# A causal attention whose value and output projections are multiplied into one matrix on the chip

## What was changed

In the first stage TensorE transposes Wv and bv and multiplies them by Wo; ScalarE writes the product Wv Wo over Wv, and VectorE adds bv Wo to bo. Since the softmax's rows sum to one after the division, the weighted values are then already the block's output, and one VectorE instruction divides and adds to XU. The transposes, copies and products with Wo per tile go; the copy of the projected values out of PSUM moves from VectorE (with bias) to ScalarE (without). The load of Wo moves ahead, into the first stage's loads. The nominal length of attention a goes from 62 to 54 and the step between tiles from 2 to 1.3, which also shifts the merged order.

```diff
-FIRST_LOADS, LATER_LOADS = 19, 13
+FIRST_LOADS, LATER_LOADS = 20, 12
-        OUT_B, LATENTS, ATT_A = ("out_b", (), 10.5), ("latents", (), 24.0), ("att_a", (), 62.0)
+        OUT_B, LATENTS, ATT_A = ("out_b", (), 10.5), ("latents", (), 24.0), ("att_a", (), 54.0)
 # TensorE, attention a
+                def fold():
+                    for mb in range(KC):
+                        for ib in range(KC):
+                            at = (KC * mb + ib) * P
+                            tr(PS[:, 2, at:at + P], WV[:, ib, mb * P:(mb + 1) * P], IDF[:, :])
+                    for mb in range(KC):
+                        last = tr(PS[:, 3, mb * P:(mb + 1) * P], BV[:, mb * P:(mb + 1) * P], IDF[:, :])
+                    last.then_inc(fold_psum, 1)
+                    pe.wait_ge(fold_ready, 2)
+                    for ib in range(KC):
+                        for mb in range(KC):
+                            at = (KC * mb + ib) * P
+                            mm(PS[:, 4, ib * C:(ib + 1) * C], WVT[:, at:at + P], WO[:, mb, :],
+                               start=(mb == 0), stop=(mb == KC - 1))
+                    for mb in range(KC):
+                        last = mm(PS[:, 3, 256:512], BVT[:, mb * P:(mb + 1) * P], WO[:, mb, :],
+                                  start=(mb == 0), stop=(mb == KC - 1))
+                    last.then_inc(fold_psum, 1)
...
                     for qt in range(NT):
-                        yield t0 + (42 + 2 * qt) * kf
+                        yield t0 + (42 + 1.3 * qt) * kf
...
                         if qt >= 2:
-                            pe.wait_ge(ya_ready, qt - 1)
+                            pe.wait_ge(o_added, qt - 1)
...
-                        out_rows(qt, YA, WO, B7)
-                        yield t0 + (45.2 + 2 * qt) * kf
-                        out_product(qt, WO, B7)
...
-                yield from side_by_side(values(), outputs())
+                yield from values()
 # ScalarE, attention a
+                    ac.activation(WVT, PS[:, 2, :], ACT.Copy).then_inc(fold_ready, 1)
+                    ac.activation(BVT, PS[:, 3, 0:256], ACT.Copy).then_inc(fold_ready, 1)
+                    act.wait_ge(fold_psum, 2)
+                    ac.activation(WV[:, :, :], PS[:, 4, :].rearrange("p (k n) -> p k n", k=KC),
+                                  ACT.Copy).then_inc(fold_ready, 1)
...
+                        act.wait_ge(va_psum, p + 1)
+                        ac.activation(VA[:, 2 * p:2 * p + 2, 0:C], B6.rearrange("p (t n) -> p t n", t=2),
+                                      ACT.Copy).then_inc(va_ready, 1)
...
-                for qt in range(NT):
-                    yield t0 + (44.6 + 2 * qt) * k
-                    copy_yt(qt, B7)
 # VectorE, attention a
+                    ve.tensor_tensor(BO[:, :], BO[:, :], PS[:, 3, 256:512], ALU.add).then_inc(bias_ready, 1)
...
-                    dve.wait_ge(va_psum, p + 1)
-                    ve.tensor_tensor(VA[:, 2 * p:2 * p + 2, 0:C], B6.rearrange("p (t n) -> p t n", t=2),
-                                     BV[:, :].unsqueeze(1).broadcast_to([P, 2, C]), ALU.add).then_inc(va_ready, 1)
...
-                        ve.tensor_scalar(YA, o[:, 0:C], RDA[:, qt:qt + 1], None, ALU.mult).then_inc(ya_ready, 1)
...
-                        ve.tensor_tensor(XU[:, qt, :], XU[:, qt, :], B7[:, 256:512], ALU.add).then_inc(o_added, 1)
...
+                    ve.scalar_tensor_tensor(XU[:, qt, :], o[:, 0:C], RDA[:, qt:qt + 1], XU[:, qt, :],
+                                            ALU.mult, ALU.add).then_inc(o_added, 1)
```

More of the change, by code:

```diff
@@ L255, in build @@
         VA = SC[:, 1536:1536 + NT * 257].rearrange("p (t n) -> p t n", t=NT)
-        YA = SC[:, 3592:3848]
+        WVT, BVT = SC[:, 4224:4736], SC[:, 4736:4992]
         XNF = XN[:, :, :].rearrange("p t n -> p (t n)")
@@ L344, in build @@
         apv_psum = psem("apv_psum")
-        ya_ready = psem("ya_ready")
+        fold_psum = psem("fold_psum")
+        fold_ready = psem("fold_ready")
+        bias_ready = psem("bias_ready")
         yt_psum = psem("yt_psum")
@@ L606, in _ @@
             close(0)
-            for dst, src in ((WO[:, :, :], wo), (WOB[:, :, :], wob),
+            for dst, src in ((WOB[:, :, :], wob),
                              (RAW_WKV.rearrange("p (k n) -> p k n", k=KC), wkv),
@@ L684, in att_a @@
                 pool.wait_ge(xn_ready, NT)
+                if not before:
+                    pool.wait_ge(bias_ready, 1)
                 po.memset(VA[:, :, C:C + 1], 1.0).then_inc(ones_ready, 1)
@@ L899, in products @@
                             pe.wait_ge(va_ready, p)
+                        elif not before:
+                            pe.wait_ge(fold_ready, 3)
                         for j in range(2):
@@ L921, in values @@
                         last.then_inc(apv_psum, 1)
-                def outputs():
-                    for qt in range(NT):
[L925 to L930, removed]
-                        out_rows(qt, YA, WO, B7)
-                        yield t0 + (45.2 + 2 * qt) * kf
-                        out_product(qt, WO, B7)
+                if not before:
+                    yield t0
+                    fold()
                 yield from side_by_side(transposes(), products())
@@ L1172, in prologue @@
                 load(WV[:, :, :], wv.rearrange(KPN, p=P))
+                load(WO[:, :, :], wo.rearrange(KPN, p=P))
                 load(BV[:, :], bv.rearrange("(a n) -> a n", a=1).broadcast_to([P, C]))
@@ L1218, in att_a @@
             def att_a(t0, k, before):
+                if not before:
+                    yield t0
+                    act.wait_ge(fold_psum, 1)
+                    ac.activation(WVT, PS[:, 2, :], ACT.Copy).then_inc(fold_ready, 1)
[3 more added lines that the diff above has]
+                                  ACT.Copy).then_inc(fold_ready, 1)
                 yield t0 + 4.5 * k
@@ L1477, in att_a @@
                 yield from moments(XU, t0, 4 * k)
+                if not before:
+                    dve.wait_ge(fold_psum, 2)
+                    ve.tensor_tensor(BO[:, :], BO[:, :], PS[:, 3, 256:512], ALU.add).then_inc(bias_ready, 1)
                 for p in range(4):
@@ L1504, in att_a @@
                                  ALU.mult).then_inc(amrow_ready, 1)
[L1506 to L1513, removed]
-                        ve.tensor_scalar(YA, o[:, 0:C], RDA[:, qt:qt + 1], None, ALU.mult).then_inc(ya_ready, 1)
[L1516 to L1521, removed]
-                        ve.tensor_tensor(XU[:, qt, :], XU[:, qt, :], B7[:, 256:512], ALU.add).then_inc(o_added, 1)
-                yield from side_by_side(normalised(), added())
+                for qt in range(NT):
+                    yield t0 + (43.3 + 1.3 * qt) * k
+                    o = PS[:, 5 + qt % 2, :]
+                    dve.wait_ge(apv_psum, qt + 1)
+                    step(ve.reciprocal(RDA[:, qt:qt + 1], o[:, C:C + 1]))
+                    if qt == 0:
+                        dve.wait_ge(bias_added, 1)
+                    ve.scalar_tensor_tensor(XU[:, qt, :], o[:, 0:C], RDA[:, qt:qt + 1], XU[:, qt, :],
+                                            ALU.mult, ALU.add).then_inc(o_added, 1)
             def out_b(t0, k, before):
```

## The program it belongs to

```python
share = x @ W_share + b_share                # q = k = share, for every head
v = (x @ Wv + bv)                            # 256 wide, 16 heads of 16
att = einsum('bhqd,bhkd->bhqk', q, k) * scale
att = where(causal, att, -inf)
att = softmax(att, axis=-1)                  # the same for each head
y = einsum('bhqk,bhkd->bhqd', att, v)
y = y.transpose(0, 2, 1, 3).reshape(Bt, Tt, C)
y = y @ Wo + bo
# x = x + y
```

## Baseline

| what | before |
|---|---|
| median of 3 runs | 4413.41 us |
| the profiled execution, its span | 4410.63 us, 4408.9 us |
| TensorE matmul busy | 3352.3 us (76%) |
| VectorE busy | 2808.8 us (64%) |
| ScalarE busy | 1549.7 us (35%) |
| GpSimd busy | 1744.7 us (40%) |
| mean granted TensorE clock | 0.888 |
| chain that ended last | PE 32%, DVE 27%, POOL 15%, issue 13%, ACT 6%, DMA 5% |

### Profiler output for the unedited kernel

One profiled execution on the slowest core, in us unless ns is written; L12 is line 12 of the kernel. 1 busy time (PEld: TensorE's weight loads), 2 busy tenths in 40 slices (PEclk: granted clock), 3 DMA queues, 4 the chain that ended last, 5 costly groups with the idle time before them and its releaser, 6 DMA issues.

```text
span 4408.9 us, 60132 instructions
## 1 busy us (share of the span) xinstructions
PE 3352.3 (76%) x21546; PEld 1790.8 (41%) x21546; DVE 2808.8 (64%) x6613; ACT 1549.7 (35%) x3137; POOL 1744.7 (40%) x2542
## 2 busy tenths in 40 slices
PE   5557877788768887688776887778886788768876
PEld 3322444344434444344343443344443344434324
DVE  6745584865739556585656757476583865849437
ACT  2223333333323433243333333334333333324342
POOL 2521152632526234261434515344162532626216
PEclk8779998899978998799988998889987899989988
DMA  2013101121020210202102111112101121020210
GB/s 60 1 48 78 28 12 37 34 65 36 3 57 15 65 37 3 70 1 65 37 3 70 39 30 36 34 37 65 37 4 37 34 65 36 3 66 5 67 28 10
DMA packets 96921, 160.78 MB, mean 36 GB/s; under 512 B 13904, under 2 KB 33232, under 8 KB 95568
## 3 DMA queue, kind: packets, MB, share of 16 engines
q1 hardware_dynamic: 94976, 156.03, 14.1%
q10 hardware_dynamic: 1616, 0.58, 0.1%
HBM read 81.05 MB, written 58.72 MB: 32 GB/s over the span
## 4 chain that ended last, share of the span: by engine, by line
PE 32%; DVE 27%; POOL 15%; issue 13%; ACT 6%; DMA 5%; SPq 1%; POOLq 0%; ACTq 0%; DVEq 0%; another core or an unknown queue 0%
DVE NM L1449 8%; POOL HQ L752 4%; PE PS L987 3%; PE PS L810 3%; DMA BIG<-content_parts_d 3%; PE PS L845 3%; PE PS L1122 3%; PE PS L1060 3%; PE PS L874 3%; PE PS L846 2%; POOL SC L746 2%; ACT XN L1209 2%; DVE ST L1355 2%; POOL SC L702 2%; PE PS L1119 2%
## 5 line engine op out<-in xcount | busy, mean ns | idle before, releaser
L1197 ACT ACTIVATE BIG<-PS 128x512 f32<-128x512 f32 (+3 forms) x1536 | 699.8, 488 | 817.7 <-PE PS L846 813.7
L1449 DVE TENSOR_REDUCE NM<-PS 128x1 f32<-128x512 f32 (+3 forms) x1536 | 798.8, 545 | 117.7 <-PE PS L831 101.5
L828 PE MATMUL PS<-BIG 128*128 128x512 f16 (+3 forms) x1536 | 487.3, 349 | 314.1 <-DVE NM L1449 222.1
L845 PE MATMUL PS<-BIG 128*128 128x512 f16 (+3 forms) x1536 | 522.2, 347 | 121.9 <-ACT BIG L1197 54.0
L987 PE MATMUL PS<-WGU_hi,SC 128*128 128x352 f16 x2048 | 486.9, 329 | 62.3 <-DVE SC L1566 45.6
L678 POOL TENSOR_SCALAR_AFFINE_SELECT BIG<-BIG 128x512 f32<-128x512 f32 x256 | 181.1, 707 | 866.0 <-ACT BIG L1197 864.8
L846 PE MATMUL PS<-QX,KX 128*128 128x512 f16 (+3 forms) x1536 | 518.1, 344 | 0.0
L702 POOL TENSOR_TENSOR SC<-SC 128x512 f32<-128x512 f32 x128 | 161.9, 1264 | 762.3 <-DVE SC L1627 762.3
L828 PEld LDWEIGHTS PS<-BIG 128*128 128x128 f16 x1536 | 149.7, 99 | 572.3 <-DVE NM L1449 426.9
L746 POOL TENSOR_TENSOR SC<-SC 128x352 f16<-128x352 f32 x256 | 238.1, 930 | 337.6 <-DVE SC L1393 327.6
L810 PE MATMUL PS<-BIG,VB 128*32 128x512 f32 (+3 forms) x3072 | 353.3, 535 | 18.3 <-POOL BIG L678 17.4
(11 more groups left out here) (206 smaller groups left out, 6169.5 us busy)
## 6 DMA issues: line engine op xcount, KB each, us to landing
BIG<-rope_parts_d SPq DMA_DIRECT2D x192, 256.0 KB, 4.0
rope_parts_d<-SC SPq DMA_DIRECT2D x128, 256.0 KB, 2.4
BIG<-content_parts_d SPq DMA_DIRECT2D x128, 128.0 KB, 5.6
XU<-n_L_attn_a_hidden_states SPq DMA_DIRECT2D x8, 1024.0 KB, 6.3
content_parts_d<-SC SPq DMA_DIRECT2D x64, 128.0 KB, 2.6
XV<-XU SPq DMA_DIRECT2D x8, 1024.0 KB, 4.6
out_y<-XV SPq DMA_DIRECT2D x8, 1024.0 KB, 4.5
content_parts_d<-CLQ SPq DMA_DIRECT2D x32, 128.0 KB, 2.6
```

The costliest lines, as they stand in the source:

```text
L828: last = mm(o[:, 0:w], q[:, s, qt * P:(qt + 1) * P], kk[:, s, k0:k1], start=True, stop=not diagonal)
L845: mm(o[:, 0:q1 - q0], kk[:, s, kt * P:(kt + 1) * P], q[:, s, q0:q1], start=True, stop=False)
L1197: ac.activation(PT[:, n % 2, s, 0:q1 - q0], ring(u, kind)[:, 0:q1 - q0], ACT.Exp, scale=SCALE_B).then_inc(e_done, 1)
L1449: ve.tensor_reduce(out, o[:, 0:k1 - k0], AX.X, ALU.max, negate=True).then_inc(m_done, 1)
```

## Forecast, written ahead of the run

TensorE was taken to bound the end of attention a; 74 us from seven groups plus 15 in the weights stage less 1 for the fold's load gave 88 us saved: 4325 us, range 4290 to 4368.

## On the chip

Run time went down by 0.55%.

The kernel with the folded matrix takes 4386.24 us (median of 16 runs, 4377.39 to 4396.52), the kernel before 4411.06 us over as many runs: a ratio of 0.9945, with a 95% interval of 0.9936 to 0.9953. It is faster, by 24.8 us or 0.55%; 88 us had been forecast.

The account below looks back on a forecast made before the run.

Parts of the forecast that it names:

- the end of the group: End of attention a beside group 1: TensorE bounds it; dropping transposes and Wo products saves 11.6 us, 10 to 11 after losses.
- The fused pass of VectorE: End of attention a: VectorE's passes of 0.483 and 0.422 us become one of about the shorter length, off the path.
- what comes back: Per group 1: lost cover for last short score tiles and output, plus four evictions on ScalarE, return 1 to 2 us.
- the first batch: Attention a in the weights stage: same work removed at clock 0.80, waits not covered by a group, saves about 15 us.
- the earlier load of Wo: Weights stage: the fold falls where TensorE waits for the first normalised rows; its extra load costs about 1 us.
- the third paragraph: Group 1: ScalarE's four added evictions can hold up exponentials; with the lost cover, put at 1 to 2 us per group.
- The way it would end slower: Group 1: freed tail time turns idle, four evictions ahead of exponentials cost 1 us each: about 4441 us; chance of slower 0.03.
- the seven groups 1: Attention a beside group 1, seven times: 10.5 us saved each, 74 us in all.

## Afterwards

### Why the prediction was right about the end of the group and wrong in its time

The prediction was 4325 us, 4290 to 4368; the kernel took 4386.24 us.

**The main cause.** Attention a of a batch runs beside group 1 of attention b, seven times. The change shortens its nominal length from 62 to 54, and this shifts its places in the merged instruction lists, by 0.17 nominal units where its projections begin. On ScalarE, the copies of the shared query-key projection slipped from ahead of one exponential of the group beside (24.61 against 24.70) to behind it (24.78). That exponential needs scores that TensorE makes only after the same pair's value products; so the copies, VectorE's passes behind them and TensorE's next pair of tiles all waited. With the copies alone moved ahead (the eviction right behind them), the folded kernel took 4335.85 us in place of 4386.24, a group 1 being 105.2 us in place of 111.9; with the length alone put back, 4344.02 us. The same swap made alone in the kernel before raised it from 4410.6 to 4467.77 us. About 50 us, twice the measured gain, went there. The lower mean clock of the kernel after (0.878, against 0.888 before) is not the cause of these 50 us: with the copies moved ahead it is 0.878 too.

**Right: the end of the group.** The forecast was that TensorE bounds the stretch of weighted values, and that removing two transposes and four matmul records per tile is worth 11.6 us per group, 10 to 11 after losses. From the first weighted values to the group's end it fell from 38.45 to 29.55 us, and once the copies stood in front again a whole group was 10.0 us shorter than before (115.18 to 105.21). The fused pass of VectorE, off the path, was mis-sized: 484 ns, the longer of the two passes it replaces and not the shorter.

**Right in size: what comes back, once the order is mended.** One to two us per group were set aside for the group's last short chunks, left without cover, and for the four evictions of projected values that ScalarE takes over. 11.6 us were to go and, with the copies in front, 10.0 went: 1.6 us back. The cover is lost as forecast: behind the last added rows the group now runs on for 8.56 us, 1.3 before, and TensorE idles for 3.98 of them. That the 1.6 us are this idle time was not shown.

**Nearly right: the first batch.** 15 us less 1 for the fold and its load, 14, were forecast. The next stage's first layer norm starts at 113.79 us in place of 125.85: 12.1 us. The term of 1 us for the earlier load of Wo is not settled: the later loads start at 17.90 us in place of 16.81 here, and between 0.4 us earlier and 0.8 later than before in the four other runs with the fold. TensorE's fold ran from 17.92 to 25.72 us, then idled 6.96 us until the first normalised rows.

**The step that failed** is the third paragraph's "ScalarE takes over four evictions, which can hold up exponentials. I put that at 1 to 2 us per group". The term was sought in the moved instruction, and the order of all others was taken as kept; that the changed nominal times shift the merged order is said where the change is described, and the prediction put it at nothing without a reason. In fact the reverse happened: an exponential held up the copies. In the group looked at, the part up to the last projections took 58.08 us in place of 48.86, 9.2 more; some of it came back behind them, and over seven groups the wrong order cost 6.6 us each (111.85 against 105.21), where 1 to 2 had been set aside for all losses. The evictions cost nothing to be seen: given back to VectorE alone, the kernel took 4381.57 us, and with the copies in front as well 4336.56 us, against 4335.85 us with them on ScalarE.

**The way it would end slower** came near the truth in kind: four waits per group on ScalarE. But it put 1 us on each and named the evictions; measured were 1.8, 0.8 and 2.3 us more from one pair's product to the next (for the third, 3.46 to 5.80 us), with the copies behind an exponential and not the reverse.

**What stays open.** Of the 88 us forecast, 75 came with the copies in front. In that profile the seven groups 1 gave 69.9 us where 74 had been forecast and the stages ahead of the first group 11.1, but the rest of the program, which the sum put at nothing, took 8.7 us longer. With the fold this rest, the same instructions in the same order, ran between 3.3 us shorter and 30.0 us longer than before in five profiles, the last of them on another chip; why was not tried.

### What to carry to other kernels

Where the instruction order of each engine is merged from nominal times, every change of a nominal time can change the order, on each engine by itself: work out the new places of the neighbours before forecasting, and compare the lists. An instruction that many wait for should not stand on an in-order engine behind one whose input another engine makes only later. A gain read from one stretch is safe only if the stretches ahead of it keep their order.

### What the runs showed of the hardware that was not expected

The same group 2, with the same instructions in the same order, took 107.82 us in the run with the copies moved and 111.23 us in the run with the length put back; TensorE did the same 547 matmuls in 81.81 and in 86.55 busy us. Busy times over group 2, first with the copies moved, then with the length put back:

```profile
2578.54:2686.36 107.82, 81.81 (x547) 38.82 (x547) 74.70 (x180) 42.51 (x83) 55.01 (x76) 0.91 0.16 37
```

```profile
2579.84:2691.07 111.23, 86.55 (x547) 39.88 (x547) 75.31 (x180) 42.66 (x83) 54.25 (x76) 0.85 0.16 36
```

The granted clock was 0.91 in the one and 0.85 in the other. Over seven batches groups 2 were 17.6 us longer in all in the run with the length put back (781.7 to 764.1), which outweighs its slightly shorter groups 1 (730.1 to 736.4). The two runs were made on different chips, and within the first run too groups 2 took from 107.82 us, at 0.91, to 112.15, at 0.86; so neither the program nor the chip is shown to set the clock. Why it was lower there, and in the kernel after (0.878 over the whole, against 0.888 before), was not tried. A difference of clock in stretches that a change does not touch can be as large as a term of the sum.
